# The output projection as a split product of three passes, with every engine's queue in another order

## The chip, the cores and the metric

One core of one Trainium2 chip runs the whole program. The metric is device time in microseconds (us), the median over runs. TensorE is called PE below, VectorE DVE, ScalarE ACT, GpSimd POOL and SyncE SP, as in the profile. DMAs are issued from SP's queue alone.

## The reference

A batch of 64 graphs, each with 256 nodes of 256 features, goes through two layers. Layer 0 is two graph attention steps, a layer norm, a feed-forward of 1024 hidden units with ReLU and a second layer norm. Layer 1 is attention with 8 heads, its output projection, a layer norm, a feed-forward with exact GELU and a layer norm. Cut to what matters here:

```python
h = _gat(_gat(x, adj, W1, a1), adj, W2, a2)
h = _layernorm(x + h, g_ln1, b_ln1)
x = _layernorm(h + relu(h @ w_ff1 + b_ff1) @ w_ff2 + b_ff2, g_ln2, b_ln2)
attn = softmax((x @ Wq + bq) (x @ Wk + bk)^T / sqrt(32))        # 8 heads
out = sum over r of (attn * (adj == r)) @ (x @ Wv[r] + bv[r])
attn_out = out.reshape(N, D) @ Wo + bo                           # the output projection
x = _ln(x + attn_out, g1, beta1)
x = _ln(x + gelu(x @ W1 + b1) @ W2 + b2, g2, beta2)
```

## The kernel before

The kernel works graph by graph, with several graphs in flight. Each engine has a body written out by hand (`pe_body`, `act_body`, `dve_body`, `pool_body`, `sp_body`), a fixed order of steps, and `run` calls the body once for each turn t: a few turns unrolled at both ends and a hardware loop from turn 3 to B - 4. In one turn the steps belong to different graphs: a is t + 1, b is t, c is t + 2, d is t - 1, e is t + 3 and f is t - 2. So one turn does graph attention for c and e, the first feed-forward for a and the start of it for c, the scores and values of attention for b, the second feed-forward for d, and the last norm of f. One turn stands for one graph's worth of work on each engine and is called a period below. The engines are held together by semaphores alone (`event`): a step waits for a count, and a step that is behind a waiting step on its engine waits too.

Nearly all matrix products are split products. `product` (lines 303 to 307) takes both operands as two parts, hi and lo, in the type fp32r, and issues three matmuls into one PSUM range: hi times hi, hi times lo, lo times hi. The parts are made by ACT (a copy that rounds to fp32r) and by DVE or POOL (the full value minus hi). Two kinds of product are not split: attention times values (`av_product`, line 528) and the output projection:

```python
def pe_wo(pe, g):
    pe.wait_ge(*ao_set(g, 2))
    for i in range(C):
        for k in range(C):
            last = nc.tensor.matmul(ps_ao[:, 0, i * D:(i + 1) * D], ao[:, k, nodes(i)], o_w[:, k, :],
                                    start=(k == 0), stop=(k == C - 1))
```

These are four matmuls for each graph (C is 2) on plain float32 operands, 128 x 128 by 128 x 256; the trace has two records for each of them.

Steps that are named below, with the line of their main instruction: `act_ao` (line 731) copies the row of reciprocal softmax sums out of PSUM, `dve_ao` (995) multiplies the head outputs with it, one call for each group of four heads; `pe_wo` (575) is the output projection; `dve_norm` n (865 to 877) adds the residual to the product in PSUM, which frees the bank, and takes the statistics of norm n (2 is the norm behind the output projection, 3 the last one). `pe_down` (305 to 307) is the second half of a feed-forward and `pe_up` the first; `pe_up(c, 0, 0)` writes the bank `ps_f` that `pe_down(d, 1, 1, 1)` filled and norm 3 of d reads, and `pe_up(a, 0, 1)` writes the bank `ps_ao` that `pe_wo` filled and norm 2 reads. `pe_scores` (494) and `pe_scores_turned` (514, 518) are the attention scores in both orientations, `pe_turn` (370) transposes a norm's result and `act_turned` (689) and `dve_turned` (881) split it. `pe_v` makes values, `dve_v` (905) takes them out of PSUM; the second of them sits in `ps_f`, which `pe_up(d, 1, 2)` needs next. `dve_gat_in` (807) casts the input features, `dve_gat_score` (826, 833) and `dve_gat_wh` (820) belong to graph attention, `dve_mask` (954) multiplies attention with the adjacency, `dve_least_rows` (946) copies row minima for the scores. `act_sum` (714) takes the softmax sums and is preceded by a table load.

Of the kernel before, what the change touches and what calls it, by code (L numbers as in the profile page):

```python
# [16 lines left out]
def adj_seq_kernel(nc: bass.Bass, x, xT, adjT, p0, p1, vectors, columns, out):  # L17
# [22 lines left out]
    P = 128  # L40
# [16 lines left out]
    with ctx:  # L57
# [36 lines left out]
        o_w = sb("o_w", [P, C, D])  # L94
# [37 lines left out]
        ao, rec_rows, rec_wide = sb("ao", [P, C, N]), sb("rec_rows", [P, N]), sb("rec_wide", [P, 2, C, P])  # L132
# [110 lines left out]
        rec_rows_set, ao_set = event("rec_rows_set", 2), event("ao_set", 2)  # L243
        wo_done = event("wo_done", 1)
# [41 lines left out]
        def sp_body(sp, t, nxt, gat, ff0, att1, ff1, old):  # L286

            a, b, c, d, e, f = t + 1, t, t + 2, t - 1, t + 3, t - 2
            if att1:
                sp_edges1(sp, b)  # L290
                sp_reach(sp, b)
            if gat:
                sp_nodes(sp, c)
            if nxt:
                sp_features(sp, e)
                sp_edges0(sp, e)
# [272 lines left out]
        def pe_wo(pe, g):  # L569
            if first(g):  # L570
                pe.wait_ge(o_in.sem, 16)
            pe.wait_ge(*ao_set(g, 2))
            for i in range(C):
                for k in range(C):
                    last = nc.tensor.matmul(ps_ao[:, 0, i * D:(i + 1) * D], ao[:, k, nodes(i)], o_w[:, k, :],  # L575
                                            start=(k == 0), stop=(k == C - 1))
            last.then_inc(wo_done.sem, 1)

        def pe_body(pe, t, nxt, gat, ff0, att1, ff1, old):

# [16 lines left out]
            if gat:  # L597
                pe_gat_wh1(pe, c, 1)
                if isinstance(t, int) and t == -1:
                    pe_qk_setup(pe)  # L600
            if att1:
                pe_least_turn(pe, b, 1)
            if ff0:
                pe_down(pe, a, 0, 0, 1)
                pe_down(pe, a, 0, 1, 0)
            if ff1:
                pe_turn(pe, d, 2)
            if ff0:
                pe_down(pe, a, 0, 1, 1)
            if att1:  # L610
                pe_scores_turned(pe, b, 1)
                pe_v(pe, b, 0)
                pe_flag(pe, b)
            if ff1:
                pe_up(pe, d, 1, 0)
            if att1:
                pe_v(pe, b, 1)
# [12 lines left out]
            if ff1:  # L630
                pe_up(pe, d, 1, 3)
# [4 lines left out]
            if ff0:  # L636
                pe_qk(pe, a)
            if ff1:
                pe_down(pe, d, 1, 0, 0)
# [3 lines left out]
            if ff0:  # L643
                pe_scores(pe, a, 0)
            if att1:
                pe_av_more(pe, b, 1)
            if gat:
                pe_turn(pe, c, 0)
            if ff1:
                pe_down(pe, d, 1, 0, 1)  # L650
            if nxt:
                pe_gat_rows(pe, e)
                pe_gat_cols(pe, e)
            if ff1:
                pe_down(pe, d, 1, 1, 0)
# [77 lines left out]

        def act_norm_end(act, g, n):
# [5 lines left out]
        def act_body(act, t, nxt, gat, ff0, att1, ff1, old):  # L740
# [30 lines left out]
            if gat:  # L771
                act_gat_wh(act, c, 1)
# [687 lines left out]
```

## Time and profile before

| | |
|---|---|
| time, median of 3 runs | 3078.45 us |
| lowest and highest | 3074.08 and 3078.82 us |
| profiled execution: its own time | 3077.95 us |
| profiled execution: span | 3076.2 us |
| granted PE clock, mean over the span | 0.986 |
| busy: PE, PE weight load, DVE, ACT, POOL | 96%, 87%, 77%, 79%, 59% |

The span runs from the first to the last instruction. A busy share is the time in which an engine worked on something, over the span. Matmuls are pipelined, so the duration of one matmul record is longer than its share of PE's time; what a matmul costs is read from the distance between the starts of consecutive records.

### The profile page before, as it was taken

What the parts mean: (1) busy time and instruction counts of PE and PEld (TensorE: products, weight loads), DVE (VectorE), ACT (ScalarE), POOL (GpSimd) and SP (SyncE); (2) the same over time, 40 slices, a digit from 0 to 9 for tenths busy, and PEclk for the clock granted to TensorE, in tenths of its full rate; (3) what the DMA queues carried; (4) which work ended last, traced back from release to release, by engine and by line L of the source; (5) the groups of instructions that cost most, each with busy time, mean ns of one, the idle gap of its engine ahead of it and who ended that gap; (6) DMA issues with size and microseconds to landing.
All of it is one profiled execution on the core that took longest, in us unless ns stands there. A gap on an engine that the chain in (4) does not pass through costs nothing.

```text
span 3076.2 us, 85870 instructions
## 1 busy us (share of the span) xinstructions
PE 2961.3 (96%) x30308; PEld 2675.5 (87%) x30308; DVE 2364.7 (77%) x5615; ACT 2435.4 (79%) x5962; POOL 1822.1 (59%) x1749
## 2 busy tenths in 40 slices
PE   5799999999999999999999999999999999999996
PEld 5698898898888888888888888888888888888885
DVE  5677787787787787787787787787787787787763
ACT  3588888888888888888888888888888888888874
POOL 3256666666666666666666656656656656656654
PEclk7899999999999999999999999999999999999998
DMA  3000010000010000100100110100110100110100
GB/s 142 22 29 26 31 31 24 31 31 23 32 31 23 32 31 22 32 31 21 33 31 21 33 31 21 34 31 21 34 31 21 34 31 20 34 31 20 34 15 15
DMA packets 101954, 93.68 MB, mean 30 GB/s; under 512 B 14736, under 2 KB 101008, under 8 KB 101776
## 3 DMA queue, kind: packets, MB, share of 16 engines
q1 hardware_dynamic: 101904, 93.00, 9.6%
q8 instruction: 33, 0.54, 0.1%
q14 instruction: 17, 0.14, 0.0%
HBM read 76.17 MB, written 16.78 MB: 30 GB/s over the span
## 4 chain that ended last, share of the span: by engine, by line
PE 94%; DVE 4%; ACT 1%; issue 1%; DVEq 0%; POOL 0%; DMA 0%; POOLq 0%; ACTq 0%; SPq 0%
PE ps_f L305 12%; PE ps_f L307 11%; PE ps_f L306 11%; PE ps_ao L528 8%; PE ps L305 5%; PE ps L306 5%; PE ps L307 5%; PE ps_ao L305 4%; PE ps L494 4%; PE ps L514 4%; PE ps_ao L575 4%; PE ps_g L305 3%; PE ps_g L306 3%; PE ps_g L307 3%; PE ps_ao L306 3%; PE ps_ao L307 3%
## 5 line engine op out<-in xcount | busy, mean ns | idle before, releaser
L1120 POOL TENSOR_TENSOR hid_lo<-hid_full,hid_hi 128x512 fp32r<-128x512 f32 x512 | 681.9, 1341 | 601.3 <-ACT hid_hi L700 600.6
L305 PE MATMUL ps_f<-down_w_hi,hid_hi 128*128 128x256 f32 x2048 | 589.2, 288 | 1.6 <-ACT hid_full L696 1.1
L306 PE MATMUL ps_f<-down_w_lo,hid_hi 128*128 128x256 f32 x2048 | 572.1, 279 | 0.0
L307 PE MATMUL ps_f<-down_w_hi,hid_lo 128*128 128x256 f32 x2048 | 571.8, 279 | 0.0
L714 ACT ACTIVATE ps<-ps,s_least 128x256 f32<-128x256 f32 x1024 | 457.5, 449 | 14.3 <-DVE s_least L932 7.1
L1097 POOL TENSOR_TENSOR rstd<-vareps,neg_half 128x2 f32<-128x2 f32 x256 | 181.4, 708 | 471.6 <-DVE vareps L876 471.6
L307 PEld LDWEIGHTS ps_f<-down_w_hi,hid_lo 128*128 128x128 f32 x2048 | 389.7, 190 | 0.0
L305 PEld LDWEIGHTS ps_f<-down_w_hi,hid_hi 128*128 128x128 f32 x2048 | 386.5, 189 | 2.8 <-ACT hid_full L696 1.2
L306 PEld LDWEIGHTS ps_f<-down_w_lo,hid_hi 128*128 128x128 f32 x2048 | 386.7, 189 | 0.0
L932 DVE TENSOR_REDUCE s_least<-ps 128x4 f32<-128x1024 f32 x256 | 307.3, 1222 | 94.4 <-PE ps L494 94.4
L954 DVE SCALAR_TENSOR_TENSOR masked<-adj_in,prob 128x1024 f32<-128x1024 int32 x256 | 372.3, 1496 | 9.0 <-issue 8.6
L737 ACT ACTIVATE norm<-norm,centre,rstd 128x256 f32<-128x256 f32 x512 | 273.7, 595 | 87.7 <-POOL centre L1100 87.4
L700 ACT ACTIVATE hid_hi<-hid_full 128x512 fp32r<-128x512 f32 x512 | 323.6, 632 | 16.2
L725 ACT ACTIVATE prob<-ps 128x1024 f32<-128x1024 f32 x256 | 248.5, 1024 | 98.2 <-PE ps L518 97.9
L305 PE MATMUL ps_f<-hT_hi,up_w_hi 128*128 128x256 f32 x768 | 219.3, 286 | 39.9 <-DVE norm L865 39.9
L305 PE MATMUL ps<-hT_hi,up_w_hi 128*128 128x256 f32 x768 | 227.0, 296 | 1.5 <-DVE hT_lo L881 1.5
L307 PE MATMUL ps_f<-hT_hi,up_w_lo 128*128 128x256 f32 x768 | 214.5, 279 | 0.0
L306 PE MATMUL ps_f<-hT_lo,up_w_hi 128*128 128x256 f32 x768 | 214.4, 279 | 0.0
L306 PE MATMUL ps<-hT_lo,up_w_hi 128*128 128x256 f32 x768 | 214.3, 279 | 0.0
L307 PE MATMUL ps<-hT_hi,up_w_lo 128*128 128x256 f32 x768 | 214.1, 279 | 0.0
L714 ACT ACTIVATION_READ_ACCUMULATOR ps<-ps,s_least 128x1 f32 x1024 | 213.5, 209 | 0.0
L696 ACT ACTIVATE hid_full<-ps_f,col_vectors 128x256 f32<-128x256 f32 x384 | 158.6, 464 | 62.4 <-PE ps_f L307 62.4
(171 smaller groups left out, 9490.3 us busy)
## 6 DMA issues: line engine op xcount, KB each, us to landing
adj_in<-adj_keys SPq DMA_DIRECT2D x128, 256.0 KB, 2.6
xT_in<-x_features SPq DMA_DIRECT2D x64, 256.0 KB, 2.8
norm<-x_nodes SPq DMA_DIRECT2D x64, 256.0 KB, 2.7
out_nodes<-norm SPq DMA_DIRECT2D x64, 256.0 KB, 2.1
row_vectors<-all_row_vectors SPq DMA_DIRECT2D x1, 1536.0 KB, 11.1
raw_up<-L_w_ff SPq DMA_DIRECT2D x1, 1024.0 KB, 7.9
raw_down<-L_w_ff SPq DMA_DIRECT2D x1, 1024.0 KB, 10.0
raw_v<-L_Wv SPq DMA_DIRECT2D x4, 256.0 KB, 9.7
```

The source lines that it names most:

```text
L305: nc.tensor.matmul(ps_out, left[0], right[0], start=first, stop=False)
L306: nc.tensor.matmul(ps_out, left[0], right[1], start=False, stop=False)
L307: return nc.tensor.matmul(ps_out, left[1], right[0], start=False, stop=last)
L528: done = nc.tensor.matmul(ps_ao[h * DH:(h + 1) * DH, 0, hg * N:(hg + 1) * N], v_sb[:, j, col:col + DH], weights(h, j), start=(first and j ...
L700: act.activation(hid[0][:, 2 * m:2 * m + 2, :], hid_full[:, 2 * m:2 * m + 2, :], ACT.Copy).then_inc(hid_hi[l].sem, 1)
L714: act.activation(ps1[:, h, i * N:(i + 1) * N], ps1[:, h, i * N:(i + 1) * N], ACT.Exp, bias=s_least[:, col:col + 1], scale=-1.0, accum_out= ...
L725: act.activation(prob[hg][:, 2 * m:2 * m + 2, :, :].rearrange("p h c n -> p h (c n)"), ps1[:, 2 * m:2 * m + 2, :], ACT.Exp, scale=-1.0).th ...
L737: act.activation(norm[n][:, i, :], norm[n][:, i, :], ACT.Identity, bias=centre[n][:, i:i + 1], scale=rstd[n][:, i:i + 1]).then_inc(norm_se ...
L932: dve.tensor_reduce(s_least[:, cols], ps1[:, 2 * m:2 * m + 2, :].rearrange("p b (c n) -> p (b c) n", n=N), AX.X, ALU.min).then_inc(s_least ...
L954: return nc.vector.scalar_tensor_tensor(out=masked[:, 2 * m:2 * m + 2, :], in0=edges.unsqueeze(1).broadcast_to([P, 2, C * N]), scalar=scal ...
L1097: pool.tensor_tensor(rstd[n][:], vareps[n][:], neg_half[:], ALU.pow).then_inc(rstd_set[n].sem, 1)
L1120: pool.tensor_tensor(hid[1][:, 2 * m:2 * m + 2, :], hid_full[:, 2 * m:2 * m + 2, :], value(hid[0][:, 2 * m:2 * m + 2, :]), ALU.subtract).t ...
```

## The change

The output projection becomes a `product`: the weight and the head outputs each come as hi and lo. The weight is split once at the start (`act_o_setup`, `dve_o_setup`), the head outputs for each graph and head group (`act_ao_hi`, `dve_ao_lo`). `pe_wo` now waits for the lo parts.

```diff
-        o_w = sb("o_w", [P, C, D])
+        o_w, raw_o = staged_pair("o_w", "raw_o", [P, C, D])
...
+        ao, ao_full = staged_pair("ao", "ao_full", [P, C, N])
...
         def pe_wo(pe, g):
             if first(g):
-                pe.wait_ge(o_in.sem, 16)
-            pe.wait_ge(*ao_set(g, 2))
+                pe.wait_ge(o_lo_made.sem, 1)
+            pe.wait_ge(*ao_lo_set(g, 2))
             for i in range(C):
                 for k in range(C):
-                    last = nc.tensor.matmul(ps_ao[:, 0, i * D:(i + 1) * D], ao[:, k, nodes(i)], o_w[:, k, :],
-                                            start=(k == 0), stop=(k == C - 1))
+                    last = product(ps_ao[:, 0, i * D:(i + 1) * D], cut(ao, k, nodes(i)), cut(o_w, k), k == 0, k == C - 1)
...
+        def act_ao_hi(act, g, hg):
+            act.wait_ge(*ao_set(g, hg + 1))
+            act.activation(ao[0][:, hg, :], ao_full[:, hg, :], ACT.Copy).then_inc(ao_hi_set.sem, 1)
+
+        def act_o_setup(act):
+            act.wait_ge(o_in.sem, 16)
+            act.activation(o_w[0][:], raw_o[:], ACT.Copy).then_inc(o_hi_made.sem, 1)
...
+        def dve_ao_lo(dve, g, hg):
+            dve.wait_ge(*ao_hi_set(g, hg + 1))
+            dve.tensor_tensor(ao[1][:, hg, :], ao_full[:, hg, :], value(ao[0][:, hg, :]), ALU.subtract).then_inc(ao_lo_set.sem, 1)
...
+        def dve_o_setup(dve):
+            dve.wait_ge(o_hi_made.sem, 1)
+            dve.tensor_tensor(o_w[1][:], raw_o[:], value(o_w[0]), ALU.subtract).then_inc(o_lo_made.sem, 1)
```

All five bodies are also written in another order. On SP the loads of features and nodes go ahead of the reach transfer:

```diff
                 sp_edges1(sp, b)
-                sp_reach(sp, b)
-            if gat:
-                sp_nodes(sp, c)
             if nxt:
                 sp_features(sp, e)
+            if gat:
+                sp_nodes(sp, c)
+            if att1:
+                sp_reach(sp, b)
+            if nxt:
                 sp_edges0(sp, e)
```

On PE `pe_scores_turned(b, 0)` moves from the start of the body to the end of the turn before, which leaves it in the same place, right behind `pe_wo`. The two attention-value blocks, `pe_qk`, `pe_gat_mix` and `pe_up(d, 1, 3)` change places among themselves, `pe_turn(d, 2)` goes ahead of two quarters of `pe_down(a, 0, ...)`, `pe_v(b, 1)` goes ahead of `pe_up(d, 1, 0)`, and one half of `pe_down(d, 1, 1, ...)` goes ahead of the graph attention products. The body of DVE is written from another starting point (its turn now begins with `dve_adj_top`), so most of its lines in the diff are a rotation. Three places follow in the order in which instructions stand in the loop.

The first place is PE at the end of a period: the transposes, the last matmul of `pe_up(c, 0, 0)`, the output projection and the first block of `pe_scores_turned`. Before:

```order
L503 MATMUL ps<-ident,least_cols 128x128 x2
L342 MATMUL ps_g<-ident,wh 128x128 x2
L307 MATMUL ps_f<-hT_hi,up_w_lo 128x256
L575 MATMUL ps_ao<-o_w,ao 128x256 x4
L514 MATMUL ps<-qk_parts 128x256 x12
```

With the change (the three rows of the product stand four times):

```order
L508 MATMUL ps<-ident,least_cols 128x128 x2
L347 MATMUL ps_g<-ident,wh 128x128 x2
L312 MATMUL ps_f<-hT_hi,up_w_lo 128x256
L310 MATMUL ps_ao<-o_w_hi,ao_hi 128x256
L311 MATMUL ps_ao<-o_w_lo,ao_hi 128x256
L312 MATMUL ps_ao<-o_w_hi,ao_lo 128x256
L519 MATMUL ps<-qk_parts 128x256 x12
```

Four matmuls become twelve, and the neighbours on both sides stay.

The second place is the way from the head outputs to `pe_wo`. On ACT before, from the end of norm 0 to the second half of the softmax sums:

```order
L737 ACTIVATE norm<-norm,centre,rstd 128x256 x2
L689 ACTIVATE hT_hi<-ps_g 128x512
L714 ACT_TABLE_LOAD
L714 ACTIVATE ps,s_sum<-ps,s_least 128x256 x4
L731 ACTIVATE rec_rows<-ps_ao 128x256
```

On ACT with the change:

```order
L748 ACTIVATE norm<-norm,centre,rstd 128x256 x2
L734 ACTIVATE rec_rows<-ps_ao 128x256
L692 ACTIVATE hT_hi<-ps_g 128x512
L739 ACTIVATE ao_hi<-ao_full 128x256
L717 ACT_TABLE_LOAD
L717 ACTIVATE ps,s_sum<-ps,s_least 128x256 x4
```

The copy of the reciprocal row goes ahead of the transposed norm, and one hi copy stands ahead of the four sums (the other behind them). On DVE with the change, the same stretch up to norm 2 (`norm<-ps_f` is norm 3, `norm<-ps_ao` is norm 2):

```order
L1010 TENSOR_TENSOR ao_full<-ps_ao,rec_rows 128x256
L1015 TENSOR_TENSOR ao_lo<-ao_full,ao_hi 128x256
L955 CAST least_cols<-s_least 128x8
L957 TENSOR_TENSOR least_cols<-s_least,least_cols 128x8
L830 COPY wh<-ps_g 128x4
L1015 TENSOR_TENSOR ao_lo<-ao_full,ao_hi 128x256
L880 TENSOR_TENSOR norm<-ps_f,norm 128x512
L961 CAST least_rows<-ps 128x256
L841 SCALAR_TENSOR_TENSOR score<-score 128x512
L880 TENSOR_TENSOR norm<-ps_ao,res 128x512
```

The two subtractions are new and stand ahead of norm 3; from norm 3 to norm 2 nothing has moved.

The third place is DVE between the two evictions of values. Before:

```order
L905 TENSOR_TENSOR v_sb<-ps_ao,row_vectors 128x512
L826 SCALAR_TENSOR_TENSOR score<-score 128x512
L951 RECIPROCAL s_rec<-s_sum 128x4
L905 TENSOR_TENSOR v_sb<-ps_f,row_vectors 128x512
L820 TENSOR_TENSOR wh_lo<-ps_g,wh_hi 128x2x256
L881 TENSOR_TENSOR hT_lo<-ps_ao,hT_hi 128x512
L807 CAST gT_hi<-xT_in 128x512
```

With the change:

```order
L920 TENSOR_TENSOR v_sb<-ps_ao,row_vectors 128x512
L822 CAST gT_hi<-xT_in 128x512
L916 TENSOR_LOAD more_flag
L841 SCALAR_TENSOR_TENSOR score<-score 128x512
L835 TENSOR_TENSOR wh_lo<-ps_g,wh_hi 128x2x256
L920 TENSOR_TENSOR v_sb<-ps_f,row_vectors 128x512
L896 TENSOR_TENSOR hT_lo<-ps_ao,hT_hi 128x512
```

The cast of the input features, the load of a flag into a register and the lo part of graph attention now stand ahead of the second eviction.

## Rows read from the trace of the kernel before

**Rows 1.** The page, parts 1 and 4: busy shares; the last chain by engine.

```profile
PE 2961.3 (96%) x30308; PEld 2675.5 (87%) x30308; DVE 2364.7 (77%) x5615; ACT 2435.4 (79%) x5962; POOL 1822.1 (59%) x1749
...
PE 94%; DVE 4%; ACT 1%; issue 1%; DVEq 0%; POOL 0%; DMA 0%; POOLq 0%; ACTq 0%; SPq 0%
```

**Rows 2.** Waits of PE, the longest: total us, times, longest us.

```profile
PE ps_f L305 <- DVE norm L865: 39.9, 61, 0.7
```

**Rows 3.** Timeline of PE, two ends of a period: start us, us, instruction.

```profile
1491.94 1.89 PE L575 MATMUL ps_ao<-o_w,ao 128*128 128x256 f32 x8
...
1536.62 0.36 PE L305 MATMUL ps_f<-hT_hi,up_w_hi 128*128 128x256 f32 x1 [0.67 <-DVE norm L865]
...
1538.11 1.89 PE L575 MATMUL ps_ao<-o_w,ao 128*128 128x256 f32 x8
1539.93 0.62 PE L514 MATMUL ps<-qk_parts 32*128 32x256 f32 x12
...
1541.08 0.39 PE L305 MATMUL ps_ao<-hT_hi,up_w_hi 128*128 128x256 f32 x1
```

**Rows 4.** Timeline of PE, runs of split products and the change to scores.

```profile
1506.92 0.28 PE L307 MATMUL ps_f<-down_w_hi,hid_lo 128*128 128x256 f32 x1
...
1507.94 0.28 PE L307 MATMUL ps_f<-down_w_hi,hid_lo 128*128 128x256 f32 x1
1508.15 0.63 PE L514 MATMUL ps<-qk_parts 32*128 32x256 f32 x12
...
1521.84 0.28 PE L305 MATMUL ps<-hT_hi,q_w_hi 128*128 128x256 f32 x1
...
1524.55 0.28 PE L307 MATMUL ps<-hT_hi,k_w_lo 128*128 128x256 f32 x1
```

**Rows 5.** Timeline of DVE from norm 3 to norm 2.

```profile
1535.78 0.69 DVE L865 TENSOR_TENSOR norm<-ps_f,norm 128x512 f32<-128x512 f32 x1 [1.04 <-PE ps_f L307]
...
1538.16 0.68 DVE L826 SCALAR_TENSOR_TENSOR score<-score 128x512 f32<-128x512 f32 x1
...
1540.04 0.69 DVE L865 TENSOR_TENSOR norm<-ps_ao,res 128x512 f32<-128x512 f32 x1
```

**Rows 6.** Timeline of ACT ahead of the output projection.

```profile
1529.87 0.60 ACT L689 ACTIVATE hT_hi<-ps_g 128x512 fp32r<-128x512 f32 x1 [2.35 <-PE ps_g L370]
1530.48 1.28 ACT L714 ACT_TABLE_LOAD   x1
...
1533.59 0.39 ACT L731 ACTIVATE rec_rows<-ps_ao 128x256 f32<-128x256 f32 x1
...
1536.48 0.83 ACT L672 ACTIVATE score<-ps_g,wh 128x256 f32<-128x256 f32 x2
```

**Rows 7.** Lines L700, L995, L954, L807: durations ns, least, median and most where three.

```profile
L700 ACT ACTIVATE hid_hi<-hid_full 128x512 fp32r<-128x512 f32 x512 | 323.6, 632 | 16.2
...
L995 DVE TENSOR_TENSOR ao<-ps_ao,rec_rows x128: 392/424/426, 137.4 to 3040.0; 128x256 f32<-128x256 f32 x128
...
L954 DVE SCALAR_TENSOR_TENSOR masked<-adj_in,prob x256: 1214/1222/2342, 122.9 to 3035.1; 128x1024 f32<-128x1024 int32 x128
...
L807 DVE CAST gT_hi<-xT_in x64: 415/1333/1348, 12.0 to 2900.6; 128x512 fp32r<-128x512 f32 x64
```

**Rows 8.** Timeline of DVE around the two evictions of values.

```profile
1510.99 0.69 DVE L905 TENSOR_TENSOR v_sb<-ps_ao,row_vectors 128x512 f32<-128x512 f32 x1 [0.44 <-PE ps_ao L307]
1511.60 0.68 DVE L826 SCALAR_TENSOR_TENSOR score<-score 128x512 f32<-128x512 f32 x1
...
1513.17 0.17 DVE L951 RECIPROCAL s_rec<-s_sum 128x4 f32<-128x4 f32 x1
...
1514.37 0.68 DVE L820 TENSOR_TENSOR wh_lo<-ps_g,wh_hi 128x512 fp32r<-128x512 f32 x1
```

**Rows 9.** Timeline of PE in the same stretch: behind the first values, and `pe_up(d, 1, 2)`.

```profile
1510.80 0.28 PE L305 MATMUL ps<-hT_hi,up_w_hi 128*128 128x256 f32 x1
...
1515.37 0.28 PE L305 MATMUL ps_f<-hT_hi,up_w_hi 128*128 128x256 f32 x1
```

More of the change, by code:

```diff
@@ L600, in pe_body @@
                     pe_qk_setup(pe)
+            if ff1:
+                pe_turn(pe, d, 2)
+            if ff0:
+                pe_down(pe, a, 0, 0, 1)
             if att1:
@@ L629, in pe_body @@
                 pe_av_more(pe, b, 0)
-            if ff1:
-                pe_up(pe, d, 1, 3)
+            if ff0:
+                pe_qk(pe, a)
             if gat:
@@ L635, in pe_body @@
                     pe_v_setup(pe, 0)
-            if ff0:
-                pe_qk(pe, a)
             if ff1:
+                pe_up(pe, d, 1, 3)
                 pe_down(pe, d, 1, 0, 0)
@@ L666, in pe_body @@
                 pe_wo(pe, b)
+            if ff0:
+                pe_scores_turned(pe, a, 0)
         def act_gat_pre(act, g, l):
@@ L780, in act_body @@
                     act_down_setup(act, 1)
+                    act_o_setup(act)
+            if ff0:
+                act_turned(act, a, 1)
             if ff1:
                 act_hidden(act, d, 1, 0)
+                act_hidden(act, d, 1, 1)
+            if ff0:
+                act_qk(act, a)
             if att1:
@@ L998, in dve_body @@
         def dve_body(dve, t, nxt, gat, ff0, att1, ff1, old):
             a, b, c, d, e, f = t + 1, t, t + 2, t - 1, t + 3, t - 2
+            if ff1:
+                dve_adj_top(dve, d)
+                dve_mask(dve, d, 0)
+                dve_least_rows(dve, d, 1)
+                dve_rec(dve, d, 0, 1)
+            if old:
+                dve_turned(dve, f, 2)
+            if ff1:
+                dve_reach(dve, d)
+            if att1:
+                dve_norm(dve, b, 1)
+            if ff1:
+                dve_v(dve, d, 0)
@@ new lines, in dve_body @@
+            if gat:
+                dve_gat_in(dve, c)
+                if isinstance(t, int) and t == -2:
+                    dve_both_setup(dve)
+                    dve_up_setup(dve, 0)
+            if ff1:
+                dve_flag(dve, d)
+            if ff0:
+                dve_gat_score(dve, a, 1)
+                dve_gat_wh(dve, a, 1)
+            if ff1:
+                dve_v(dve, d, 1)
+                dve_rec(dve, d, 1, 0)
+                dve_v_more(dve, d)
+            if att1:
+                dve_turned(dve, b, 1)
+                if isinstance(t, int) and t == 0:
+                    dve_qk_bias_setup(dve)
@@ new lines, in dve_body @@
+            if ff1:
+                dve_mask_more(dve, d, 0)
+            if ff0:
+                dve_gat_split(dve, a, 1)
+                if isinstance(t, int) and t == 0:
+                    dve_v_bias_setup(dve)
+                    dve_up_setup(dve, 1)
+                    dve_bias_setup(dve, 1)
+                    dve_o_setup(dve)
+            if ff1:
+                dve_rec(dve, d, 1, 1)
+            if gat:
+                dve_fence(dve, c)
+            if ff1:
+                dve_mask(dve, d, 1)
+                dve_ao(dve, d, 0)
@@ L1001, in dve_body @@
+            if ff0:
+                dve_norm(dve, a, 0)
+            if att1:
+                dve_qk_lo(dve, b)
+                dve_least(dve, b, 0, 0)
             if ff0:
@@ L1135, in pool_body @@
             a, b, c, d, e, f = t + 1, t, t + 2, t - 1, t + 3, t - 2
+            if ff0:
+                pool_hidden(pool, a, 0, 0)
+            if att1:
+                pool_affine(pool, b, 1)
             if ff1:
@@ L1198, in sp_setup @@
             sp.dma_start(raw_down[1][:], rows(p1["W2"])).then_inc(down_in[1].sem, 16)
-            sp.dma_start(o_w[:], rows(p1["Wo"])).then_inc(o_in.sem, 16)
+            sp.dma_start(raw_o[:], rows(p1["Wo"])).then_inc(o_in.sem, 16)
         W_TURNED = 1
```

126 lines of the change are left out of this document (36 added, 90 removed).

## The prediction

> **What bounds the kernel now.** I read the page's busy shares and its last chain first. PE is busy 96% of the span and holds 94% of the chain [rows 1]; ACT and DVE stand at 79% and 77%, so they have room on average and only their order can hurt. Next I read what PE waits for: one wait recurs, 61 times and 39.9 us in all, in front of `pe_up(c, 0, 0)`, until norm 3 on DVE has read the bank `ps_f` [rows 2]. Then I read one period on PE's timeline: from one output projection to the next it is 1538.11 - 1491.94 = 46.17 us, with that wait of 0.67 just ahead of the projection [rows 3]. So time is won by shortening PE's work, as long as the instructions that PE meets afterwards are ready earlier too. A change of under 0.2% (6 us) could not be told from none here.
>
> **The projection on PE.** Its four float32 matmuls take 1539.93 - 1538.11 = 1.82 us a graph [rows 3]. The new form is twelve split-product matmuls of the same shape as those around it. Their pace has two values in the same period: (1507.94 - 1506.92) / 9 = 113 ns, and (1524.55 - 1521.84) / 23 = 118 ns [rows 4]; the operands' shape does not decide which. Twelve cost 1.36 to 1.41. The step from split products to scores shows 1508.15 - 1507.94 = 0.21 in place of 0.12 [rows 4], 0.09 more, which the new neighbourhood has and the old 1.82 contains already. So 1.45 to 1.50, and PE's own work falls by 0.32 to 0.37 us a graph.
>
> The Trainium skill (FP8 and Floating Point Precision, section TensorE Precision Notes) says that a true FP32 product takes four passes through the array, so 16 passes become 12 here. At 118 ns a pass that estimate would be 0.47 us a graph; the measured records give less, and the sum goes by them.
>
> **How much of that arrives.** Behind the projection come `pe_scores_turned` and then `pe_up(a, 0, 1)`, which needs norm 2 to have read `ps_ao`. DVE goes from norm 3 (starts 1535.78, when `ps_f` is complete) through the row copy and the graph attention score (1538.16) to norm 2 at 1540.04 without a long gap, and reads `ps_ao` until 1540.04 + 0.69 = 1540.73 [rows 5]. That stretch of DVE is not moved and not shortened, and it is tied to the end of `pe_down`, not to the projection. PE follows a finished norm by 1536.62 - (1535.78 + 0.69) = 0.15 [rows 3, 5], so it can start `pe_up(a, 0, 1)` at 1540.88 at the earliest. It starts at 1541.08 now [rows 3]. Of the 0.32 to 0.37, only **0.20 us a period** arrives; the rest turns into a new wait of 0.12 to 0.17 on norm 2. This is the step I lean on most.
>
> **The parts of the head outputs.** ACT gets two copies of 128 x 256 a graph. A copy of that shape out of PSUM takes 0.39 [rows 6], and the existing hi copy of 128 x 512 takes 0.632 [rows 7], so one is between 0.32 and 0.63; I take 0.39, the same shape. DVE gets two subtractions; the product of the same shape takes 0.42 [rows 7]. That adds 0.8 us to each engine in a period of 46.17, where each has over 9 us free.
>
> Where they stand: ACT's stretch runs from 1529.87 to the graph attention score at 1536.48, which ends 0.83 later, 1537.31 [rows 6]. DVE wants that score at 1538.16 [rows 5], a slack of 0.85. Two copies take 0.78 of it; since the copy of the reciprocal row now comes first and may run before 1529.87, 0.39 of that can come back. Left: 0.07 to 0.46. The last lo part: 1529.87, reciprocal row 0.39, transposed norm 0.61, hi copy 0.39, table load and four sums 3.11 (1530.48 to 1533.59), hi copy 0.39, subtraction 0.42 with 0.15 to hand over, 1535.33, against norm 3 at 1535.78 [rows 5, 6]. Slack 0.45, and over 2.5 us to `pe_wo` at 1538.11. I cost both at nothing; if that cover is gone, each 0.1 us is 0.1 us a period.
>
> **The other moves.** On DVE a cast, a register load and the lo part of graph attention go ahead of the second eviction of values. From the first eviction at 1510.99: 0.61 to the next instruction, the cast 0.415 to 1.333 [rows 7], the score 1513.17 - 1511.60 = 1.57, the lo part 0.68, the eviction 0.69 [rows 8]: done at 1514.96 to 1515.87, and 0.15 for PE. On PE the two steps that change places there are both still ahead of `pe_up(d, 1, 2)`, so it comes 4.57 behind the first values as now, 1515.37 [rows 9]. With the short cast there is 0.26 left, with the long one 0.65 is missing; the register load adds between 0 and 0.44, as it is hidden in an idle 0.44 now [rows 8]. I take the short cast: in its new place POOL has a norm step to wait for on ACT. Ahead of `dve_least_rows(b, 1)` stand two masks, 2.44 together and up to 4.68 [rows 7]; PE has two quarters of `pe_down` of 12 matmuls, 2.7 us, between the transpose that feeds the copy and its use, and the masks start before that transpose. Cost nothing; uncovered, at most the 2.24 between the two. The two value steps, the score block of attention and SP's loads move too, but none of the waits of PE that recur now is for them [rows 2]: nothing, and I let 0.1 a period either way stand for them.
>
> At the start the weight split adds an ACT copy of 128 x 512, 0.63 [rows 7], and a DVE subtraction not far from it; at the end the last graph has nothing beside its parts. I take 2 us for both, between 0 (hidden) and 3.
>
> **Sum.** 3077.95 (the profiled execution's own time; the median is 0.5 above it) - 61 x 0.20 + 2 = 3067.75, **3068 us**. With 0.1 more or less a period this case reaches from 3062 to 3074.
>
> **Rivals.** *All of PE's gain arrives*: 0.32 to 0.37 a period, if DVE's stretch to norm 2 gets shorter or starts sooner. 3077.95 - 21 + 2 = 3059. Against it: nothing is taken out of that stretch [rows 5]. Chance 0.12.
>
> *The pace eats it*: the split products change between 113 and 118 ns by something the rows do not name [rows 4]. If 40 more of a period's split products fall to the slow pace, 40 x 4.5 ns = 0.18 a period is lost and the time is 3077.95 - 1 + 2 = 3079. It can as well go the other way, which adds to the rival above. Chance of no difference 0.22.
>
> *ACT late at the score* (slower): if a hi copy takes 0.63, the two take 1.26 against a slack of 0.85, the score reaches DVE 0.41 late, and norm 2 and `pe_up(a, 0, 1)` with it. It decides from 0.43 a copy on when nothing comes back. 0.41 - 0.20 = 0.21 more a period, 3077.95 + 13 + 2 = 3093. For it: the slack is the smallest that I found. Against: the same shape at 0.39 [rows 6]. Chance 0.10.
>
> *DVE late with the values* (slower): with the cast at 1.333 `pe_up(d, 1, 2)` starts 0.65 late: 0.45 more a period, 3077.95 + 27 + 2 = 3107. It decides from a cast of about 0.68 on, register load not counted. For it: 1.333 is the median now [rows 7]. Against: POOL's neighbour there is another. Chance 0.13. The Trainium skill (SBUF — State Buffer, section Who interferes with whom) says that VectorE and GpSimd share one pair of ports, that casts in a two-port mode and operations with two SBUF inputs contend for it with GpSimd, and that whoever comes second is blocked for a whole instruction. By that rule the cast is long wherever POOL is busy, and the two new subtractions can be held as well; the spread of the cast and of the masks [rows 7] agrees.
>
> That the projection does not become faster at all I exclude: its instructions are of a form that the trace has thousands of.
>
> **How the numbers follow.** The forecast has 0.43, the full gain 0.12, no difference 0.22, the two slower cases 0.23. Faster by over 0.2%: 0.55; within 0.2%: 0.22; slower: 0.23. The range, 3052 to 3096, takes in the full gain with part of the fast pace and the late score; it leaves out the late values and tails.
>
> **What would show it.** Right: a period of 45.9 to 46.0; the projection at 1.4 to 1.5; the wait for norm 3 still near 0.67, and a new wait of PE in front of `pe_up(a, 0, 1)` for norm 2. ACT and DVE each some 50 us busier. Wrong: a wait for values, scores or the head outputs' parts among PE's longest, norm 3 starting later behind the end of `pe_down` than now, or a period that changes by more than its waits and the projection explain, which would be the pace.

## The result, and the profile after

The changed kernel takes 3048.58 us (median; 3044.0 to 3049.88) against 3078.64 for the kernel before on the same chip: ratio 0.9902, 95% interval 0.9891 to 0.9914. The profiled execution stands at 3049.88, span 3048.1. That is faster, as forecast, but from one profiled execution to the other it is 3077.95 - 3049.88 = 28 us where 10 were forecast, and the time lies below the range.

The page after, parts 1 and 4, beside [rows 1]:

```profile
PE 2930.9 (96%) x30564; PEld 2671.7 (88%) x30564; DVE 2462.9 (81%) x5744; ACT 2463.6 (81%) x6091; POOL 1806.6 (59%) x1749
...
PE 93%; DVE 3%; ACT 1%; issue 1%; DMA 0%; DVEq 0%; POOL 0%; SPq 0%; POOLq 0%; ACTq 0%
```

PE's longest wait that recurs is the one of [rows 2], and no other wait has joined it. The wait for norm 2 that I forecast is not in the list:

```profile
PE ps_f L310 <- DVE norm L880: 39.5, 61, 1.0
```

PE's timeline after, from the wait for norm 3 to `pe_up(a, 0, 1)`, beside [rows 3]. The rows are `pe_up(c, 0, 0)`, the first and last product of the projection, `pe_scores_turned` and `pe_up(a, 0, 1)`:

```profile
1520.94 0.36 PE L310 MATMUL ps_f<-hT_hi,up_w_hi 128*128 128x256 f32 x1 [0.65 <-DVE norm L880]
...
1522.43 0.28 PE L310 MATMUL ps_ao<-o_w_hi,ao_hi 128*128 128x256 f32 x1
...
1523.73 0.28 PE L312 MATMUL ps_ao<-o_w_hi,ao_lo 128*128 128x256 f32 x1
1523.94 0.63 PE L519 MATMUL ps<-qk_parts 32*128 32x256 f32 x12
...
1525.09 0.39 PE L310 MATMUL ps_ao<-hT_hi,up_w_hi 128*128 128x256 f32 x1
```

The projection takes 1523.94 - 1522.43 = 1.51 here, and `pe_up(a, 0, 1)` follows without a wait: 1525.09 - 1523.94 = 1.15, as before (1541.08 - 1539.93 [rows 3]).

The period is read from the tile view of the projection's operands, with the first and last start in a window of 500 to 2700 us. First before, then after:

```profile
L575 PE MATMUL ps_ao<-o_w,ao x384: 377/379/381, 522.4 to 2693.8; 128*128 128x256 f32 x192
```

```profile
L310 PE MATMUL ps_ao<-o_w_hi,ao_hi x192: 276/278/281, 516.7 to 2666.4; 128*128 128x256 f32 x192
```

Eight records a graph before, four after: 48 projections, 47 periods. The last record starts 1.51 and 1.06 us behind the first of its own projection, so a period took (2171.4 - 1.51) / 47 = 46.17 and takes (2149.7 - 1.06) / 47 = 45.72: 0.45 less. 61 x 0.45 = 27 of the 28 us lie in the steady period. By starts on PE, mean over these 47 periods, it is made up so (us):

| stretch of PE | before | after | difference |
|---|---|---|---|
| `pe_up(c, 0, 0)` and the projection | 3.31 | 2.95 | -0.36 |
| run of 60 products behind the first attention values | 7.17 | 6.91 | -0.27 |
| run of 48 with `pe_down(d, 1, ...)`, wait for norm 3 | 6.82 | 6.76 | -0.06 |
| `pe_up(a, 0, 3)`, the graph attention mix, quarters of `pe_down(a, 0, ...)` with the transposes | 9.38 | 9.48 | +0.09 |
| `pe_up(d, 1, 1)` and `(1, 2)` | 2.82 | 2.91 | +0.09 |
| `pe_up(a, 0, 1)` and `(0, 2)`; values with `pe_up(d, 1, 0)` | 7.21 | 7.25 | +0.05 |
| all else | 9.46 | 9.46 | 0.00 |

A run here is a stretch of split products without a pause. In the fourth stretch the +0.09 lies in the quarters and transposes alone (6.45 to 6.54). So the projection's gain is there in full, and the rest, which is the pace of other split products, faster in some runs and slower in others, and 0.02 at the wait for norm 3, brings 0.09 more.

### The profile page after: what moved, and what is told of

Same layout as the page of the kernel before. It is cut to its first block, busy times and chain, and to the rows that moved or that the text cites. A ratio compares the mean times of both kernels' runs of the same rounds, so it can differ in the third digit from the quotient of the medians.

```text
span 3048.1 us, 86292 instructions
## 1 busy us (share of the span) xinstructions
PE 2930.9 (96%) x30564; PEld 2671.7 (88%) x30564; DVE 2462.9 (81%) x5744; ACT 2463.6 (81%) x6091; POOL 1806.6 (59%) x1749
## 4 chain that ended last, share of the span: by engine, by line
PE 93%; DVE 3%; ACT 1%; issue 1%; DMA 0%; DVEq 0%; POOL 0%; SPq 0%; POOLq 0%; ACTq 0%
PE ps_f L310 12%; PE ps_f L311 12%; PE ps_f L312 12%; PE ps_ao L533 8%; PE ps L310 5%; PE ps_ao L310 5%; PE ps L311 5%; PE ps L312 5%; PE ps L499 4%; PE ps_ao L311 4%; PE ps_ao L312 4%; PE ps L519 4%; PE ps_g L311 3%; PE ps_g L312 3%; PE ps_g L310 3%; PE ps_ao L375 2%
## 5 line engine op out<-in xcount | busy, mean ns | idle before, releaser
L1146 POOL TENSOR_TENSOR hid_lo<-hid_full,hid_hi 128x512 fp32r<-128x512 f32 x512 | 732.3, 1440 | 463.0 <-ACT hid_hi L703 462.5
L969 DVE SCALAR_TENSOR_TENSOR masked<-adj_in,prob 128x1024 f32<-128x1024 int32 x256 | 386.0, 1548 | 98.9 <-PE ps_ao L533 82.5
L1156 POOL COPY rec_wide<-s_rec 128x256 f32<-128x256 f32 x128 | 51.0, 398 | 415.9 <-DVE s_rec L966 415.9
L1138 POOL TENSOR_TENSOR norm<-norm,row_vectors 128x512 f32<-128x512 f32 x128 | 165.3, 1291 | 141.7 <-ACT norm L748 141.7
L310 PE MATMUL ps<-hT_hi,up_w_hi 128*128 128x256 f32 x768 | 220.1, 287 | 1.5 <-DVE hT_lo L896 1.5
```

The costliest lines, as they stand in the source:

```text
L310: nc.tensor.matmul(ps_out, left[0], right[0], start=first, stop=False)
L969: return nc.vector.scalar_tensor_tensor(out=masked[:, 2 * m:2 * m + 2, :], in0=edges.unsqueeze(1).broadcast_to([P, 2, C * N]), scalar=scal ...
L1146: pool.tensor_tensor(hid[1][:, 2 * m:2 * m + 2, :], hid_full[:, 2 * m:2 * m + 2, :], value(hid[0][:, 2 * m:2 * m + 2, :]), ALU.subtract).t ...
```

## The experiments

Each run stands beside the kernel before on the same chip. Periods are worked out as above.

| run | us | ratio, 95% interval | period |
|---|---|---|---|
| changed kernel | 3048.58 | 0.9902 (0.9891 to 0.9914) | 45.72 |
| e1_product_only | 3057.02 | 0.9943 (0.9926 to 0.9960) | 45.77 |
| e2_order_only | 3070.69 | 0.9984 (0.9973 to 0.9995) | 46.04 |
| e5_before_dve_later | 3076.65 | 0.9999 (0.9989 to 1.0009) | 46.13 |
| e6_after_dve_later | 3062.35 | 0.9954 (0.9938 to 0.9971) | 45.84 |
| e3_one_pass | 3037.09 | 0.9886 (0.9866 to 0.9906) | 45.53 |
| e7_wo_first | 3039.78 | 0.9877 (0.9860 to 0.9894) | 45.50 |
| e8_wo_first_norm2_first | 3176.12 | 1.0322 (1.0305 to 1.0339) | 47.81 |
| e9_wo_first_read_first | 3035.12 | 0.9869 (0.9852 to 0.9885) | 45.41 |
| e4_block_back | 3044.40 | 0.9905 (0.9888 to 0.9921) | 45.67 |
| e10_values_together | 3060.59 | 0.9943 (0.9925 to 0.9962) | 45.85 |
| e11_transposes_moved | 3228.74 | 1.0490 (1.0472 to 1.0507) | 48.52 |
| e12_product_and_values | 3039.54 | 0.9878 (0.9862 to 0.9895) | 45.53 |
| e13_transposes_back | 3094.28 | 1.0059 (1.0042 to 1.0076) | 46.43 |
| e14_and_wo_first | 3081.43 | 1.0020 (1.0010 to 1.0029) | 46.23 |

### The product alone and the order alone

e1, on the order of before (with the parts' steps and `o_w` split as in the change):

```diff
-                    last = nc.tensor.matmul(ps_ao[...], ao[:, k, nodes(i)], o_w[:, k, :], ...)
+                    last = product(ps_ao[...], cut(ao, k, nodes(i)), cut(o_w, k), k == 0, k == C - 1)
```

> The order of before on every queue, with the projection as a split product; only the hi and lo parts of the head outputs (and the two steps that change places with them on ACT) stand where the changed kernel has them. Theory A (norm 2 waited for the projection itself, so that PE's whole gain arrives): the two steps up(c,0,0) and projection take 0.36 us less a graph, 61 x 0.36 = 22 us, 3056 to 3058. Theory B (my prediction: norm 2 on DVE comes when it came before, and PE waits for it): 61 x 0.20 = 12 us, 3066 to 3068, with a new wait for norm 2 in PE's list. Theory C (the order brought the gain): 3075 to 3080.

e2 is the reverse of that edit, on the order of the change.

> The order of the changed kernel on every queue, with the projection in float32 from whole head outputs, without their parts and without the split of the weights. Theory A: the projection is at 1.82 us again and norm 2 behind it, so the time is near before, less the 0.07 to 0.09 us a period that other stretches of PE gained: 3072 to 3075. Theory B: about the same, 3073 to 3079. Theory C (the order brought the gain): 3050 to 3056.

e1 gave 3057 us and no wait for norm 2: theory A. Its period fell by 0.39, of which the two steps of projection and `pe_up(c, 0, 0)` are 0.38 by PE's starts. e2 kept 1.82 for the projection and lost 0.13 a period, somewhat more than expected, all of it in the pace of products elsewhere and the norm 3 gap. So the product brings most, the order a little. How it does so is seen in DVE's rows on the same order of before. In e1, from norm 3 to norm 2:

```profile
1526.81 0.69 DVE L881 TENSOR_TENSOR norm<-ps_f,norm 128x512 f32<-128x512 f32 x1 [0.21 <-PE ps_f L310]
...
1530.84 0.09 DVE L849 DVE_READ_ACCUMULATOR2_ANT g_least<- 128x1 f32 x1
1530.84 0.69 DVE L881 TENSOR_TENSOR norm<-ps_ao,res 128x512 f32<-128x512 f32 x1
```

The stretch is 1530.84 - 1526.81 = 4.03, against 1540.04 - 1535.78 = 4.26 before [rows 5]. Norm 2 starts with the last read of `g_least`, as the next instruction does there when nothing holds it. In the kernel before, that read stands ahead of norm 2's 1540.04 [rows 5] at:

```profile
1539.81 0.08 DVE L833 DVE_READ_ACCUMULATOR2_ANT g_least<- 128x1 f32 x1
```

The difference, 1540.04 - 1539.81 = 0.23, is the wait that I took for a part of DVE's work. The projection's record ends at 1538.11 + 1.89 = 1540.00 [rows 3]. In e2, with the float32 projection, the gap is there again, 1535.89 - 1535.71 = 0.18:

```profile
1535.71 0.08 DVE L845 DVE_READ_ACCUMULATOR2_ANT g_least<- 128x1 f32 x1
1535.89 0.69 DVE L877 TENSOR_TENSOR norm<-ps_ao,res 128x512 f32<-128x512 f32 x1
```

In the changed kernel it is gone, and the stretch from norm 3 is 1524.14 - 1520.11 = 4.03 as in e1:

```profile
1520.11 0.69 DVE L880 TENSOR_TENSOR norm<-ps_f,norm 128x512 f32<-128x512 f32 x1 [0.95 <-PE ps_f L312]
...
1524.14 0.08 DVE L848 DVE_READ_ACCUMULATOR2_ANT g_least<- 128x1 f32 x1
1524.14 0.69 DVE L880 TENSOR_TENSOR norm<-ps_ao,res 128x512 f32<-128x512 f32 x1
```

With 0.69 to read the bank and 0.15 to hand over, PE could start `pe_up(a, 0, 1)` at 1524.98 and does so at 1525.09, 0.11 later. The lines view has the same for the whole span, before and after; behind the second bar stands DVE's idle time ahead of norm 2, 11.7 us and 1.5:

```profile
L865 DVE TENSOR_TENSOR norm<-ps_ao,res 128x512 f32<-128x512 f32 x64 | 44.2, 691 | 11.7 <-PE ps_ao L575 3.4
```

```profile
L880 DVE TENSOR_TENSOR norm<-ps_ao,res 128x512 f32<-128x512 f32 x64 | 44.0, 687 | 1.5 <-PE ps_ao L312 1.5
```

### How far DVE's stretch was from mattering

e5 (on the kernel before) and e6 (on the changed one) lengthen that stretch:

```diff
+            if hg == 0:
+                dve.tensor_copy(rec_spare[:], ps1[:, 0, 0:N])
             dve.tensor_copy(least_rows[:], ps1[:, 0, 0:N]).then_inc(least_rows_set.sem, 1)
```

> The kernel before with one more copy of 128x256 from PSUM into a spare tile on DVE, between norm 3 and norm 2; its result is not used. A copy there takes 0.42, and 0.33 from start to start. Theory A (in the kernel before norm 2 waited for the projection, with 0.23 of DVE's stretch hidden in that wait and 0.2 more ahead of PE): the copy goes into these 0.4 us and the time stays within 3 us of before. Theory B (my prediction: norm 2 is set by DVE's stretch from norm 3, PE has 0.20 beyond it): 0.13 to 0.22 a period more, 8 to 13 us slower than before, and a wait for norm 2 of that size in PE's list.

> The changed kernel with the same spare copy. Theory A: DVE's stretch stands only 0.11 behind PE there, so 0.22 to 0.31 a period comes back, 13 to 19 us: 9 to 15 us faster than before in place of 29, and PE waits 0.3 to 0.4 a period for norm 2. If DVE has more room there than the rows show: 27 to 31 us faster than before.

e5 left the time where it was (0.9999), though the copy took its 0.33. DVE in e5:

```profile
1534.73 0.69 DVE L866 TENSOR_TENSOR norm<-ps_f,norm 128x512 f32<-128x512 f32 x1 [1.04 <-PE ps_f L308]
...
1536.78 0.42 DVE L948 CAST rec_spare<-ps 128x256 fp32r<-128x256 f32 x1
...
1539.09 0.08 DVE L834 DVE_READ_ACCUMULATOR2_ANT g_least<- 128x1 f32 x1
1539.09 0.68 DVE L866 TENSOR_TENSOR norm<-ps_ao,res 128x512 f32<-128x512 f32 x1
```

The stretch is 4.36 = 4.03 + 0.33, and only 0.10 longer than before, since the copy first fills the 0.23. Theory B would have cost 8 to 13 us. In e6 the same copy left 12 us of the gain (3062.35 against 3074.68), inside theory A's 9 to 15. By PE's starts the step ahead of `pe_up(a, 0, 1)` grew from 0.21 to 0.43, so 0.21 a period, just under what was expected, is a wait for norm 2. The list of waits does not show it, as it is too short for that; 0.09 came back in the pace of the products beside it, so that the period grew by 0.12 only. The two profiled executions differ by 3063.06 - 3049.88 = 13 us; 61 x 0.12 = 7 of them lie in the periods, and 4 ahead of the first projection, which starts at 155.0 in place of 151.4. So it is the wait that bears theory A out, and the time only in part.

e3 goes the other way and shortens PE's side.

```diff
-                    last = product(ps_ao[...], cut(ao, k, nodes(i)), cut(o_w, k), k == 0, k == C - 1)
+                    last = nc.tensor.matmul(ps_ao[...], ao[0][:, k, nodes(i)], o_w[0][:, k, :], ...)
```

> The changed kernel with 4 matmuls in place of 12 in the projection (hi part by hi part; the two products with the lo parts are left out, the parts are still made). 8 x 0.115 = 0.92 us less PE work a period. If DVE's stretch from norm 3 to norm 2 now stands about 0.1 us behind the projection (norm 2 read at 1524.98 with the hand-over, PE there at 1525.09), no more than some 0.1 to 0.2 us a period arrives, 3037 to 3043, and a wait of 0.7 to 0.8 for norm 2 stands in PE's list. If nothing of DVE stands there: 61 x 0.92 = 56 us, about 2993.

```profile
PE ps_ao L310 <- DVE norm L881: 43.2, 61, 1.6
```

That is the first wait of PE's list in e3: 43.2 / 61 = 0.71 a period for norm 2. Of 0.92 us less work 0.19 arrives, the upper end of what was expected. So DVE's stretch does become the limit, but 0.1 to 0.2 us behind the point that the changed kernel reaches, where my prediction had it 0.12 to 0.17 ahead of that point.

e7 moves the projection into the wait for norm 3:

```diff
+            if att1:
+                pe_wo(pe, b)
             if gat:
                 pe_up(pe, c, 0, 0)
-            if att1:
-                pe_wo(pe, b)
```

> The changed kernel with the projection ahead of up(c,0,0) on PE, so that it fills the 0.65 us in which PE waits for norm 3. Theory A: norm 2 on DVE stays where it is, behind norm 3 and the score, so PE meets it at up(a,0,1) and at most 0.11 to 0.15 a period arrives: 33 to 40 us faster than before, with a wait of some 0.5 for norm 2. If norm 2 follows the projection forward: 0.65 a period, some 68 us faster than before.

PE in e7, from the projection over `pe_scores_turned` to `pe_up(a, 0, 1)`:

```profile
1518.83 0.36 PE L310 MATMUL ps_ao<-o_w_hi,ao_hi 128*128 128x256 f32 x1
...
1521.75 0.63 PE L519 MATMUL ps<-qk_parts 32*128 32x256 f32 x12
...
1523.65 0.39 PE L310 MATMUL ps_ao<-hT_hi,up_w_hi 128*128 128x256 f32 x1 [0.69 <-DVE norm L880]
```

The wait for norm 3 is gone and a wait of 0.69 for norm 2 has taken its place; 0.22 a period arrives, somewhat more than the 0.11 to 0.15 expected. Here the mechanism that I had forecast for the changed kernel is seen.

e8 is e7 with norm 2 ahead of the graph attention score on DVE (shown), and on ACT the probabilities ahead of the exponentials:

```diff
+            if ff1:
+                dve_norm(dve, d, 2)
             if gat:
                 dve_gat_score(dve, c, 0)
-            if ff1:
-                dve_norm(dve, d, 2)
```

> The run with the projection first, and norm 2 on DVE ahead of the graph attention score (on ACT the probabilities ahead of the exponentials that need the score). Theory A: with the limit of DVE gone, the wait for norm 3 is filled and 0.5 to 0.65 a period arrives: 59 to 68 us faster than before. Against it: the score, 1.4 us later, is waited for at the graph attention mix, or POOL's norm chain at norm 0; then 30 to 45 us faster than before.

It missed in sign: PE waits 118.5 us in all for ACT's eviction of the hidden quarters. Those are queued on ACT behind the exponentials, which now wait for the late score. ACT in e8, the first exponential and the eviction behind it:

```profile
1497.89 0.51 ACT L685 ACTIVATE score<-score,g_least 128x256 f32<-128x256 f32 x1 [1.70 <-DVE g_least L848]
...
1498.89 0.81 ACT L699 ACTIVATE hid_full<-ps_ao,col_vectors 128x256 f32<-128x256 f32 x2
```

e9 is e8 with only norm 2's first instruction moved, the one that frees the bank; the statistics of norm 2 stay behind the score:

```diff
                               residual[:].rearrange("p c n -> p (c n)"), ALU.add).then_inc(ysum[n].sem, 1)
+            if n != 2:
+                dve_norm_rest(dve, g, n)
```

> The run with the projection first, and on DVE only the first instruction of norm 2 (the one that reads ps_ao, 0.69) ahead of the graph attention score, its statistics behind it; on ACT the probabilities ahead of the exponentials. Theory A: PE then meets norm 2 already read, and the 0.76 that it waits for it in the run with the projection first is won: up to 61 x 0.76 = 46 us more, some 80 us faster than before. Against it: the exponentials end 1.7 us later on ACT, and the hi part of attention weights behind them on DVE 0.3 later, with some 0.3 of room at the mix; then 45 to 75 us faster.

There the wait for norm 2 is gone, but beside e7 only 0.09 a period is won. By PE's starts, 0.20 more passes between the scores and `pe_up(a, 0, 3)`, which needs ACT's eviction of a hidden quarter, and 0.46 more from there through the mix, 0.33 of it just ahead of the mix, which needs the attention weights. ACT's eviction in e9, behind the exponentials, and PE's next product:

```profile
1520.38 0.83 ACT L699 ACTIVATE hid_full<-ps_ao,col_vectors 128x256 f32<-128x256 f32 x2
```

```profile
1521.27 0.39 PE L310 MATMUL ps_ao<-hT_hi,up_w_hi 128*128 128x256 f32 x1
```

The eviction ends at 1521.21. The limit has moved on to the order of ACT that costs e8 so much, and the gain is below the 45 to 75 us that I had expected.

### Where the pace comes from

e4 undoes, in the changed kernel, the block around the run of 60 (and the place of `act_qk` on ACT with it):

```diff
+            if ff1:
+                pe_up(pe, d, 1, 3)
             if gat:
                 pe_gat_mix(pe, c, 1)
+            if ff0:
+                pe_qk(pe, a)
             if ff1:
-                pe_up(pe, d, 1, 3)
                 pe_down(pe, d, 1, 0, 0)
```

> The changed kernel with one block of PE put back as it was (last quarter of up of the second half, mix, q and k, in place of q and k, mix, last quarter), and q and k's evictions on ACT with it. If the place of that block is what brought its 60 products from 118 to 113 ns: 0.265 us a period back, 61 x 0.265 = 16 us, 3064 to 3066. If the pace there hangs on something else: 3046 to 3052.

The run stayed at 6.91: the order inside it does not set its pace. e10 and e11 make the two other moves of PE singly in the kernel before, e10 this one:

```diff
                 pe_flag(pe, b)
+                pe_v(pe, b, 1)
             if ff1:
                 pe_up(pe, d, 1, 0)
             if att1:
-                pe_v(pe, b, 1)
                 pe_v_more(pe, b)
```

> The kernel before with one move of the changed kernel on PE alone: the second value step directly behind the first, ahead of up(d,1,0). The theory on the pace: a run of split products takes its pace from what PE did just ahead of it, so this move changes the two runs behind it as in the changed kernel (up(d,1,1) and (1,2) from 2.82 to 2.91, the run of 60 from 7.17 to 6.91): 0.17 a period less, 10 us faster than before, if no wait for a value's eviction is added. If the pace hangs on other moves: within 3 us of before, with 2.82 and 7.17.

The ends of the run of 60 before, after and in e10 (its first product, and the transpose that follows it):

```profile
1518.91 0.39 PE L305 MATMUL ps<-hT_hi,up_w_hi 128*128 128x256 f32 x1
...
1526.09 0.38 PE L541 MATMUL ps_ao<-ident,rec_wide 128*128 128x128 f32 x2
```

```profile
1549.36 0.38 PE L310 MATMUL ps<-hT_hi,q_w_hi 128*128 128x256 f32 x1
...
1556.27 0.38 PE L546 MATMUL ps_ao<-ident,rec_wide 128*128 128x128 f32 x2
```

```profile
1511.71 0.39 PE L305 MATMUL ps<-hT_hi,up_w_hi 128*128 128x256 f32 x1
...
1518.63 0.38 PE L541 MATMUL ps_ao<-ident,rec_wide 128*128 128x128 f32 x2
```

7.18, 6.91 and 6.92. One step moved ahead of twelve products on PE, with no wait changed, brings 0.32 a period (0.25 in this run, 0.09 in the run of 48). But `pe_up(d, 1, 1)` and `(1, 2)`, which stand closer behind the moved step, stayed at 2.82, so the theory that a run takes its pace from what stands just ahead of it falls.

e11 makes the move of the transposes:

```diff
+            if ff1:
+                pe_turn(pe, d, 2)
+            if ff0:
+                pe_down(pe, a, 0, 0, 1)
             if att1:
                 pe_least_turn(pe, b, 1)
             if ff0:
-                pe_down(pe, a, 0, 0, 1)
                 pe_down(pe, a, 0, 1, 0)
-            if ff1:
-                pe_turn(pe, d, 2)
-            if ff0:
                 pe_down(pe, a, 0, 1, 1)
```

> The kernel before with the other move of the changed kernel on PE alone: the transposes of norm 2 and of the score minima in their new places among the quarters of down. By the same theory the runs between them change as in the changed kernel (the stretch of down and transposes 0.10 longer a period), and those behind the value steps do not: 3 to 6 us slower than before. If the pace of the run of 60 changes here, the move that sets it is this one: up to 10 us faster.

Its time is that of a wait: ACT ends norm 2 too late for the early transpose when its own order is the old one.

```profile
PE ps_ao L370 <- ACT norm L737: 105.8, 67, 5.0
```

By PE's starts the 24 products behind the transpose of the score minima went from 2.82 to 2.95 in the mean, towards the 3.01 of the changed kernel, and the run of 60 from 7.17 to 7.01, though nothing beside it was moved. With waits added elsewhere that does not single out a cause.

e13 is e11's edit reversed in the changed kernel.

> The changed kernel with PE's two transposes among the quarters of down put back where before has them. The runs around them took 9.38 us there and 9.48 in the changed kernel: if their place makes that difference, 0.10 a period less, 6 us faster than the changed kernel (35 faster than before). If the transpose of norm 2 now comes late for ACT, which takes it ahead of the graph attention scores of the second layer: a wait of ACT for it, and the same time as the changed kernel or more.

Also slower, by another wait than the one I named. The transpose of the score minima now asks for ACT's sums too early:

```profile
PE ps L508 <- ACT ps L717: 30.1, 62, 2.2
```

The 24 products behind these transposes did fall from 3.01 to 2.82 by PE's starts, so their slow pace in the changed kernel belongs to this place; the wait costs more. The orders of PE and ACT there hold only together.

e12 is e1 with e10's edit, and e14 is e12 with e7's:

> The order of before with the split product and its parts (as in the run with the product only), and the second value step on PE moved up behind the first. If the two effects are independent, their periods add: 46.17 - 0.39 - 0.32 = 45.45 us, 3078 - 61 x 0.71 = 3033 to 3036, faster than the changed kernel, whose other moves then cost it some 0.25 a period. If the product only came cheap because the pace behind it changed, or the other way round: 45.7 to 45.8 a period, 3047 to 3058.

> The order of before with the split product, the second value step moved up and the projection ahead of up(c,0,0). The last brought 0.22 a period in the changed kernel; the second lo part ends within 0.1 us of where PE asks for it here, so 0.1 to 0.25 a period less than the run with the product and the values: 3018 to 3030, with PE waiting about 0.7 for norm 2.

e12 gave 45.53, nearly the sum: 0.64 less a period in place of 0.71. The run of 48 kept its old pace (5.77) and accounts for the rest. So two edits on the order of before, the product and one step of PE, give more than the whole change, by 0.19 a period. e14 missed. With the order of before, the projection in front leads PE into two waits:

```profile
PE ps_ao L308 <- DVE norm L881: 36.5, 61, 0.7
PE ps_g L345 <- DVE wh L831: 34.7, 64, 3.1
```

e7, e9 and e12 beat both kernels by their periods, by 0.19 to 0.31 beside the changed one; e4 at 45.67 is level with it, and e3 leaves out eight of the twelve matmuls. e9 has the lowest time measured here, 0.9869 of before.

## Why the prediction was wrong

That PE's work sets the time was right. The step that failed is the one I leaned on most, **how much of that arrives**. I wrote that DVE's stretch from norm 3 to norm 2 is "tied to the end of `pe_down`, not to the projection". It was tied to both: its last 0.23 was norm 2 waiting for the projection itself (e1, e2, e5). Without that wait norm 2 starts 4.03 behind norm 3, at 1539.81, and PE can start `pe_up(a, 0, 1)` at 1539.81 + 0.69 + 0.15 = 1540.65, so the room was 1541.08 - 1540.65 = 0.43 and not 0.20. PE meets norm 2 already read, the forecast wait of 0.12 to 0.17 does not come, and the projection's 0.36 arrives in place of 0.20. The rows that I chose [rows 5] left out the instruction just ahead of norm 2, and a gap this short has no bracket in the timeline.

- *The projection on PE*: right. 1.48 in the mean and 1.51 by the rows above, 1.45 to 1.50 forecast; 0.36 less a graph by the stretch with `pe_up(c, 0, 0)`, 0.32 to 0.37 forecast. The Trainium skill (FP8 and Floating Point Precision, section TensorE Precision Notes) counts four passes for a true FP32 product, from which I had estimated 0.47 as the gain; the measured 0.36 decides. By that count a float32 pass takes 0.108 us here, an estimate from the 0.431 that a float32 matmul takes (two records, 0.2155 from start to start); a split pass takes 0.113 or 0.118, so part of the saved quarter goes into the pace.
- *How much arrives*: wrong, 0.16 x 61 = 10 us of the miss of 18.
- *The pace*: named as a rival and as able to go the other way, but put at nothing in the sum, with 0.1 either way in the range around it. It and the gap at norm 3 brought 0.09 x 61 = 5 us more.
- *Setup and tail*: 2 us forecast. Outside the steady period about 0.6 us was won (3077.95 - 3049.88 = 28.07 in all, less 61 x 0.45 = 27.45): the other 3 us.
- *The parts*: without cost, as forecast, though a price was off. Here are the rows of the lines view for lo part, hi part and the cast of the graph's input:

```profile
L1015 DVE TENSOR_TENSOR ao_lo<-ao_full,ao_hi 128x256 fp32r<-128x256 f32 x128 | 102.9, 804 | 4.2 <-ACT ao_hi L739 0.9
...
L739 ACT ACTIVATE ao_hi<-ao_full 128x256 fp32r<-128x256 f32 x128 | 53.5, 418 | 0.3 <-DVE ao_full L1010 0.2
...
L822 DVE CAST gT_hi<-xT_in 128x512 fp32r<-128x512 f32 x64 | 26.8, 418 | 0.0
```

The hi copy is at 418 ns (390 taken). ACT's stretch from the transposed norm to the graph attention score is 1520.86 - 1514.25 = 6.61 as before (1536.48 - 1529.87 [rows 6]): the two copies came in and the reciprocal row went out. The slack at the score is 0.74, where 0.07 to 0.46 was forecast. A lo part is at 804 in the mean, where 420 was taken, because one of the two runs beside POOL. The two on DVE, then POOL's add:

```profile
1516.95 1.21 DVE L1015 TENSOR_TENSOR ao_lo<-ao_full,ao_hi 128x256 fp32r<-128x256 f32 x1
...
1518.73 0.43 DVE L1015 TENSOR_TENSOR ao_lo<-ao_full,ao_hi 128x256 fp32r<-128x256 f32 x1
```

```profile
1516.58 1.30 POOL L1141 TENSOR_TENSOR res<-res,row_vectors 128x512 f32<-128x512 f32 x1
```

The first starts inside POOL's add and ends, at 1518.16, after it. The Trainium skill (SBUF — State Buffer, section Who interferes with whom) says that a VectorE instruction with two SBUF inputs contends with a GpSimd instruction that reads SBUF; the trace agrees, 1.21 beside 0.43. Of all 128 lo parts 62 took about 1.2, each of them started inside a POOL instruction; 66 took about 0.42, and one of these started so. The second lo part still ends at 1519.16, ahead of norm 3 at 1520.11.

- *The values*: the cast took the short duration, 418 in place of a mean of 1262 before, as taken, and no wait for values recurs. The reason given for it bears out: before, 59 of the 64 casts ran beside a POOL instruction and took about 1.33, the other five 0.415; after, 61 ran beside none, and all 64 were short. *The masks*: no cost, as forecast.
- *Busy times*: DVE is 98 us busier and ACT 28, where some 50 each were forecast. No wait of PE grew by it.
- *Rivals*: "all of PE's gain arrives" is what happened, at 0.12, by its own condition that the stretch gets shorter; I had argued against it from the same rows that hid the wait. Its 3059 was still 9 above the profiled execution, by the pace and the two ends. The late score and the late values did not come. "The pace eats it" went the other way.

## What to carry to other kernels

Before an engine's stretch is taken for a limit, look at the last instruction ahead of its end. If the next one starts later behind it than such instructions do elsewhere in the trace, the stretch may end in a wait, and a shorter producer then shortens it too; lengthening the stretch a little, as e5 does, tells. A step on the bound engine is worth trying in two or three places even where no wait changes: here one such move was worth 0.32 us a period, nearly as much as the product. And a bubble filled on one engine is worth only the distance to the next engine's limit, 0.22 of 0.65 here.

## What the runs showed of the hardware

*Two paces.* Split products of one shape run at 113 or 118 ns, and can keep the pace through a whole run of 60 and in every steady period of a kernel: 6.91 or 7.17 us for the same 60, at a granted clock of 1.00 in both. The projection in the changed kernel changes from period to period between 1.45 and 1.51 us. Which pace a run takes changed with a step moved elsewhere on PE (e10) and not with the order inside the run (e4). Why is open.

*The clock after an idle stretch.* In e8 PE stood idle for 1.95 us in front of `pe_up(a, 0, 3)`, behind the scores, while it waited for ACT:

```profile
1496.83 0.98 PE L499 MATMUL ps<-qk_parts 32*128 32x256 f32 x24
1499.76 0.48 PE L310 MATMUL ps_ao<-hT_hi,up_w_hi 128*128 128x256 f32 x1 [1.95 <-ACT hid_full L699]
...
1503.24 0.33 PE L311 MATMUL ps_g<-wh_lo,att_s_hi 128*128 128x258 f32 x1
```

The windows of e8 (length, busy time and instructions of PE, weight loads, DVE, ACT, POOL, then PE's granted clock, DMA; an instruction that reaches into a window counts in it):

```profile
1497.80:1499.70 1.90, 0.01 (x4) 0.00 (x0) 1.31 (x6) 1.81 (x6) 1.83 (x2) 1.00 0.96 305
1499.80:1501.80 2.00, 2.00 (x10) 2.00 (x11) 1.97 (x4) 1.92 (x4) 1.46 (x2) 0.53 0.12 43
1501.80:1503.20 1.40, 1.40 (x8) 1.40 (x8) 1.22 (x2) 0.58 (x2) 1.33 (x2) 0.50 0.00 0
1503.40:1505.40 2.00, 2.00 (x20) 2.00 (x18) 0.95 (x3) 1.97 (x6) 1.20 (x1) 1.00 0.00 0
```

Behind the wait the granted clock was 0.50, the lower of its two levels (1.2 GHz), and the first 16 products took 1503.24 - 1499.76 = 3.48 us, for which 16 x 0.118 = 1.89 are enough at 118 ns. So that wait cost some 1.6 us more than itself. In the mean of e8's periods the 36 products behind the wait took 5.33 us, against 4.31 in e7, 1.0 more. The waits of 0.65 to 0.7 us in front of `pe_up(c, 0, 0)` show no such stretch behind them: the twelve products there take 1522.43 - 1520.94 = 1.49 in the changed kernel.
